# The scan phase's last tail issued inside the first pass of the attention phase

### What is the reference?

```python
h = layernorm(x) * (1 + ca) + sa                 # 16 sequences of 512 tokens, 256 wide
xz = h @ W_in.T; x_ssm, z = split(xz)            # 512 wide each
dt = softplus(x_ssm @ W_dt.T + b_dt)
y = selective_scan(x_ssm, A, B_mat, C_mat, dt)   # 16 states for each of 512 channels
y = (y + x_ssm * D) * silu(z)
x1 = x + ga * (y @ W_out.T) * sigmoid(gate)      # the tail begins here
h2 = layernorm(x1) * (1 + cb) + sb               # and ends here
for l in range(2):                               # the second phase, two layers
    q, k, v = split(shift(h2) @ wqkv[l])
    q, k = rotary(l2norm(q) * qs, l2norm(k) * ksc)
    h2 = h2 + local_attention(q, k, v) @ wo[l]
    a, g = split(layernorm(shift(h2)) @ w1[l] + b1[l])
    h2 = h2 + (a * gelu(g)) @ w2[l] + b2[l]
out = x1 + gb * h2
```

### What does the change do?

The list of steps that the scan phase issues leaves out the tail's steps of the last sequence. Each engine hands its tail functions to the second phase (`first.tail`), and the first pass of that phase calls them at places given in `FIRST_ORDER`, which is written anew. Buffers that the tail still reads (`w_out_t`, `x_t1`, `u1`, `ident`, `mean_mat`, `ln_eps`) are placed where the second phase's first pass writes nothing. In the second phase's bank table banks 4 and 6 are exchanged, so that the first pass leaves the two work banks 6 and 7 to the tail; their first users wait for the tail's last step. The loads of `w_1`, `w_2` and the three early spare pieces no longer wait for the tail's stores; those of the later pieces, `w_o` and the short vectors still do.

```diff
+LAST_U_AT, TAIL_AT = 137088, 194432
@@ class Banks, wait_free
+        else:
+            if bank in self.busy:
+                eng.wait_ge(*self.busy[bank])
@@ mixer_pass
+        w_out_t = tail_sb("w_out_t", [P, INNER_CHUNKS, DIM])
+        last_x_t = tail_sb("x_t1", [P, CHUNKS, SEQ])
+        ident = tail_sb("ident", [P, P])
+        mean_mat = tail_sb("mean_mat", [P, P])
+        ln_eps = tail_sb("ln_eps", [P, 1])
+        last_u = nc.alloc_sbuf_tensor_at("a_u1", [P, INNER_CHUNKS, SEQ], F32, offset=LAST_U_AT)
...
-                    if lead in leads and name in steps:
+                    if lead in leads and name in steps and not (name in TAIL_STEPS and i + lead == BATCH - 1):
...
+        first.banks_free = (h2_done.sem, h2_done.at(BATCH))
...
+            first.tail["PE"] = {"out": project_out, "mean2": mean_tail, "var2": var_tail}
+            first.tail["ACT"] = {"sq2": square_tail, "dev2": deviation_tail, "h2": modulate_tail}
+            first.tail["DVE"] = {"res": residual, "cen2": centre_tail, "xn2": normalise_tail}
@@ FIRST_ORDER
-pq:0 psq:0 pk:0 pss:0 pnorm:0 prate:0 vc:0 prot:0 v:0 psq:1 prate:1 padd:0 pss:1 pnorm:1 vc:1 pk:1 prot:1 v:1 pq:1
-hxload:0 padd:1 psq:2 pss:2 ptr:0 ptc:0 pnorm:2 vc:2 pq:2 pk:2 v:2 prot:2 ptr:1 prate:2 psq:3 padd:2 pq:3 pss:3
-ptc:1 prate:3 hxs:0 pnorm:3 ptc:2 vc:3 prot:3 v:3 padd:3 pk:3 ptc:3 pn:0.0 ptr:2 pn:0.1
+out:0 pq:0 pk:0 res:0 psq:0 pss:0 prate:0 pnorm:0 out:1 v:0 res:1 x1store:0 vc:0 prot:0 mean2:0 pk:1 pq:1 psq:1
+padd:0 cen2:0 sq2:0 pss:1 prate:1 var2:0 pnorm:1 v:1 dev2:0 vc:1 prot:1 padd:1 xn2:0 h2:0 h2store:0 hxload:0 ptr:0
+pq:2 pk:2 psq:2 pss:2 ptc:0 v:2 prate:2 pnorm:2 vc:2 prot:2 ptr:1 padd:2 pk:3 pq:3 psq:3 pss:3 ptc:1 prate:3 hxs:0
+pnorm:3 ptr:2 ptc:2 v:3 vc:3 prot:3 padd:3 ptc:3 pn:0.0 pn:0.1
@@ stack_pass
-        psum = Banks(banks_all, uses, uses_of(FIRST_PASS), SEQS, {f"y{i}": BATCH for i in range(2)})
+        psum = Banks(banks_all, uses, uses_of(FIRST_PASS), SEQS, {f"y{i}": BATCH for i in range(2)}, {6: first.banks_free, 7: first.banks_free})
...
+                    if i < 0 and name in tail:
+                        tail[name](BATCH - 1, 1, *at)
@@ load_first
                 sp.wait_ge(qkv_cut, len(qkv_loaded))
+                for n in early:
+                    load_spare(n)
+
+            def load_rest():
+
                 for stored, count in first.stored:
                     sp.wait_ge(stored, count)
...
-                for n in range(len(spare) - 1):
+                for n in late[:-1]:
                     load_spare(n)
                 load_w_o(0)
```

More of the change, by code:

```diff
@@ L8 @@
 from contextlib import ExitStack
+import math
 import numpy as np
@@ L69, with __init__ @@
 class Banks:
-    def __init__(self, tiles, uses, first, count, since):
+    def __init__(self, tiles, uses, first, count, since, busy):
         self.tiles, self.uses, self.first, self.count, self.since = tiles, uses, first, count, since
+        self.busy = busy
         self.at = {use[0]: n for n, use in enumerate(uses)}
@@ L144 @@
     -1: "out res x1store mean2 cen2 sq2 var2 dev2 xn2 h2 h2store"}
+TAIL_STEPS = MIXER_STEPS[-1].split()
 MIXER_LEAD = {step: lead for lead, steps in MIXER_STEPS.items() for step in steps.split()}
@@ L248, in mixer_pass @@
                      y_sum[0][:], y_sum[1][:], work[:, 0, :], work[:, 1, :]]
-        ident = sb("ident", [P, P])
-        mean_mat = sb("mean_mat", [P, P])
         pick = sb("pick", [P, STATES])
-        picks = sb("picks", [P, STATES, P], BF16)
         skip_mat = sb("skip_mat", [P, INNER_CHUNKS, P])
@@ L259, in mixer_pass @@
         w_bc_in = [sb(f"w_bc_in{i}", [P, CHUNKS, 2 * STATES]) for i in range(2)]
-        w_out_t = sb("w_out_t", [P, INNER_CHUNKS, DIM])
+        h_upper, h_lower = (sb(f"h_part{i}", [P, CHUNKS, SEQ]) for i in range(2))
+        picks = sb("picks", [P, STATES, P], BF16)
         neg_a = sb("neg_a", [P, INNER_CHUNKS, STATES])
@@ L263, in mixer_pass @@
         skip_d = sb("skip_d", [P, INNER_CHUNKS])
-        ln_eps = sb("ln_eps", [P, 1])
         half_cut = sb("half_cut", [P, 2, 1])
@@ L270, in mixer_pass, with tail_sb, keep_until @@
         token_shift = sb("token_shift", [P, TILES])
+        bc = sb("bc", [2 * STATES, SEQ])
+        bc_mid = sb("bc_mid", [2 * STATES, SEQ], BF16)
+        bc_parts = [sb(f"bc_parts{i}", [P, SEQ], BF16) for i in range(2)]
+        at_tail = TAIL_AT
+        def tail_sb(name, shape):
+            nonlocal at_tail
+            at_tail += 4 * math.prod(shape[1:])
+            return nc.alloc_sbuf_tensor_at("a_" + name, shape, F32, offset=at_tail - 4 * math.prod(shape[1:]), align_bytes=4)
+        def keep_until(at):
+            assert nc.sbuf_base <= at
+            if nc.sbuf_base < at:
+                sb(f"kept{at}", [P, (at - nc.sbuf_base) // 4])
+        w_out_t = tail_sb("w_out_t", [P, INNER_CHUNKS, DIM])
[4 more added lines that the diff above has]
+        last_u = nc.alloc_sbuf_tensor_at("a_u1", [P, INNER_CHUNKS, SEQ], F32, offset=LAST_U_AT)
         units = list(range(UNITS))
@@ L390, in mixer_pass @@
                       half_cut, skip_mat, signals, sems_cleared, (neg_mean, token_rate), load_first_x, first_statistics)
-        x_t = [sb(f"x_t{i}", [P, CHUNKS, SEQ]) for i in range(2)]
-        h_upper, h_lower = (sb(f"h_part{i}", [P, CHUNKS, SEQ]) for i in range(2))
+        x_t = [sb("x_t0", [P, CHUNKS, SEQ]), last_x_t]
         xs = [sb(f"xs{i}", [P, INNER_CHUNKS, SEQ]) for i in range(2)]
@@ L397, in mixer_pass @@
         dt = [sb(f"dt{i}", [P, INNER_CHUNKS, SEQ]) for i in range(2)]
[L398 to L401, removed]
+        u = [sb("u0", [P, INNER_CHUNKS, SEQ]), last_u]
+        c_wide = [sb("c_wide0", [P, GROUP, SEQ])]
+        keep_until(LAST_U_AT + 4 * INNER_CHUNKS * SEQ)
+        c_wide += [sb(f"c_wide{i}", [P, GROUP, SEQ]) for i in range(1, C_SLOTS)]
+        b_wide = [sb(f"b_wide{i}", [P, GROUP, SEQ]) for i in range(B_SLOTS)]
         decay = [sb(f"decay{i}", [P, GROUP, SEQ]) for i in range(DECAY_SLOTS)]
-        state = [sb(f"state{i}", [P, GROUP, SEQ]) for i in range(STATE_SLOTS)]
-        c_wide = [sb(f"c_wide{i}", [P, GROUP, SEQ]) for i in range(C_SLOTS)]
-        b_wide = [sb(f"b_wide{i}", [P, GROUP, SEQ]) for i in range(B_SLOTS)]
+        state = [sb(f"state{i}", [P, GROUP, SEQ]) for i in range(3)]
+        assert nc.sbuf_base == TAIL_AT
+        keep_until(-(-at_tail // 32) * 32)
+        state += [sb(f"state{i}", [P, GROUP, SEQ]) for i in range(3, STATE_SLOTS)]
         yv = u
@@ L483, in store_x1 @@
             def store_x1(s, slot, _):
[L484 to L488, removed]
                 wait(sp, x1_done, s, CHUNKS)
@@ L497, in _ @@
                           "h2store": store_h2})
+            for signal, per_pass in ((xs_full, INNER_CHUNKS), (z_full, INNER_CHUNKS), (bc_full, 1), (dt_full, INNER_CHUNKS)):
+                wait(sp, signal, BATCH - 1, per_pass)
+            wait(sp, h2_stored, 0, 1)
+            first.load(sp)
+            first.tail["SP"] = {"x1store": store_x1, "h2store": store_h2}
         @block.tensor
@@ L852 @@
 BANK_OF = """
[L853 to L857, removed]
+q_t3:4 k_t3:3 v3:0 s0_0_0:4 s0_0_1:3 s0_1_0:7 s0_1_1:2 s1_0_0:0 s1_0_1:1 s1_1_0:6 s1_1_1:5 wo0:3 k0:1 q0:4 wo1:0 v0:2
+v1:5 pt0_0:7 pt0_1:0 mean:0 s2_0_0:5 s2_0_1:3 pt1_0:3 pt1_1:1 pt1_2:6 pt1_3:7 q1:0 k1:4 v2:3 var:2 o0:6 s2_1_0:6
+s2_1_1:7 q_t0:2 k_t0:5 q2:0 o1:6 s3_0_0:2 s3_0_1:4 g0:7 a0:2 g1:3 a1:5 k2:1 s3_1_0:3 s3_1_1:5 g2:4 a2:7 q_t1:4 k_t1:5
+g3:2 a3:5 pt2_0:7 g4:1 a4:6 pt2_1:7 wd0:4 wd1:0 pt2_2:3 g5:5 pt2_3:7 k3:1 pt3_0:6 q3:6 pt3_1:7 pt3_2:3 pt3_3:2 q_t2:5
+k_t2:3 o2:6 o3:5 y0:1 y1:7
 """
@@ L869 @@
 FIRST_ORDER = """
-pq:0 psq:0 pk:0 pss:0 pnorm:0 prate:0 vc:0 prot:0 v:0 psq:1 prate:1 padd:0 pss:1 pnorm:1 vc:1 pk:1 prot:1 v:1 pq:1
-hxload:0 padd:1 psq:2 pss:2 ptr:0 ptc:0 pnorm:2 vc:2 pq:2 pk:2 v:2 prot:2 ptr:1 prate:2 psq:3 padd:2 pq:3 pss:3
-ptc:1 prate:3 hxs:0 pnorm:3 ptc:2 vc:3 prot:3 v:3 padd:3 pk:3 ptc:3 pn:0.0 ptr:2 pn:0.1
-"""
-FIRST_STEPS = [at for at in steps_of(FIRST_ORDER) if at in LEADING]
-FIRST_PASS = [LEADING[at] for at in FIRST_STEPS] + [step for at, step in LEADING.items() if at not in FIRST_STEPS]
+out:0 pq:0 pk:0 res:0 psq:0 pss:0 prate:0 pnorm:0 out:1 v:0 res:1 x1store:0 vc:0 prot:0 mean2:0 pk:1 pq:1 psq:1
+padd:0 cen2:0 sq2:0 pss:1 prate:1 var2:0 pnorm:1 v:1 dev2:0 vc:1 prot:1 padd:1 xn2:0 h2:0 h2store:0 hxload:0 ptr:0
+pq:2 pk:2 psq:2 pss:2 ptc:0 v:2 prate:2 pnorm:2 vc:2 prot:2 ptr:1 padd:2 pk:3 pq:3 psq:3 pss:3 ptc:1 prate:3 hxs:0
+pnorm:3 ptr:2 ptc:2 v:3 vc:3 prot:3 padd:3 ptc:3 pn:0.0 pn:0.1
+"""
+FIRST_STEPS = steps_of(FIRST_ORDER)
+FIRST_PASS = [LEADING.get(at, (at[0], -1, *at[1:])) for at in FIRST_STEPS if at in LEADING or at[0] in TAIL_STEPS]
+FIRST_PASS += [step for at, step in LEADING.items() if at not in FIRST_STEPS]
 TABLE_STEPS = [(name, k) for name, _, k, *_ in SCHEDULE if name in ("gelu", "exp", "prate", "dev")]
@@ L1174, in keys_of, with pipeline @@
             return (0, 2 * WINDOW) if w else (WINDOW, 2 * WINDOW)
```

(25 more changed lines are left out.)

### What did one profiled run look like?

How to read it: one execution, slowest core, us unless ns; L and a number is a source line. 1 busy time by engine, 2 the same in 40 slices (tenths; PEclk the granted TensorE clock), 3 DMA queues, 4 the chain that set the end, 5 groups by cost and what they waited for, 6 DMA issues and landing times.

```text
span 4135.6 us, 61076 instructions
## 1 busy us (share of the span) xinstructions
PE 3954.6 (96%) x19870; PEld 2681.6 (65%) x19870; DVE 3612.4 (87%) x6114; ACT 2746.1 (66%) x5896; POOL 2694.6 (65%) x1298
## 2 busy tenths in 40 slices
PE   7999999999999999769999999999999999999997
PEld 4444444444444444247888888888888888888885
DVE  4999999999999999778878888888888788888884
ACT  6677777777777776345666667676766666676764
POOL 3999999999999999754444535444444445353442
PEclk8999999999999999879999999999999999999998
DMA  3333333333333333241000000001020100001010
GB/s 105 118 123 123 123 123 123 123 123 123 123 123 123 123 123 117 93 139 42 16 32 16 27 21 21 27 20 63 21 79 22 42 22 32 32 25 38 21 37 26
DMA packets 119610, 295.11 MB, mean 71 GB/s; under 512 B 21288, under 2 KB 45664, under 8 KB 119296
## 3 DMA queue, kind: packets, MB, share of 16 engines
q1 hardware_dynamic: 117424, 291.15, 21.2%
q10 hardware_dynamic: 1872, 0.05, 0.0%
HBM read 248.52 MB, written 42.64 MB: 70 GB/s over the span
## 4 chain that ended last, share of the span: by engine, by line
PE 28%; DVE 16%; ACT 7%; issue 5%; POOL 1%; DVEq 0%; SPq 0%; DMA 0%; ACTq 0%; POOLq 0%
PE b_bank L1497 6%; PE b_bank L1348 6%; PE b_bank L1441 4%; PE b_bank L1427 3%; PE b_bank L1411 3%; ACT b_scores L1576 2%; PE b_bank L1400 2%; DVE b_scores L1810 2%; DVE b_qk_rot L1775 2%; PE b_bank L1476 2%; DVE b_qk L1759 2%; PE b_bank L1380 1%; DVE b_probs_t L1823 1%; DVE b_hn_part L1868 1%; ACT b_h_part L1649 1%
## 5 line engine op out<-in xcount | busy, mean ns | idle before, releaser
L824 POOL TENSOR_TENSOR a_state<-a_state,a_c_wide 128x1024 f32<-128x1024 f32 x512 | 1194.4, 2366 | 19.7 <-DVE a_state L766 19.7
L1706 POOL TENSOR_TENSOR b_scores<-b_scores,b_row_rate 128x1024 f32<-128x1024 f32 (+1 forms) x256 | 488.2, 1918 | 821.3 <-DVE b_row_rate L1827 821.3
L584 PE MATMUL a_y_sum<-a_state,a_ident 128*128 128x512 f32 x2048 | 951.4, 597 | 6.8 <-POOL a_state L824 6.8
L766 DVE TENSOR_TENSOR_SCAN a_state<-a_decay,a_slot 128x1024 f32<-128x1024 f32 x352 | 789.8, 2275 | 0.7
L584 PEld LDWEIGHTS a_y_sum<-a_state,a_ident 128*128 128x128 f32 x2048 | 387.3, 191 | 383.2 <-issue 316.7
L1348 PE MATMUL b_bank<-b_w_qkv,b_hx_part 128*128 128x512 f32 x2304 | 616.0, 408 | 18.6 <-DVE b_w_qkv L1922 8.5
L1679 POOL TENSOR_TENSOR b_by_cos<-b_qk,b_rotary 128x1024 f32<-128x1024 f32 x128 | 336.4, 2628 | 322.7 <-DVE b_qk L1759 320.6
L1576 ACT ACTIVATE b_scores<-b_scores,b_row_bias 128x256 f32<-128x256 f32 (+1 forms) x1024 | 480.4, 472 | 91.7 <-DVE b_row_bias L1816 91.6
L695 ACT ACTIVATE a_decay<-a_dt,a_neg_a 128x512 f32<-128x512 f32 x704 | 455.1, 712 | 114.3 <-DVE a_state L766 113.9
L1476 PE MATMUL b_bank<-b_hn_part,b_w 128*128 128x512 f32 x2112 | 512.6, 395 | 6.3 <-DVE b_hn_part L1730 6.2
L1348 PEld LDWEIGHTS b_bank<-b_w_qkv,b_hx_part 128*128 128x128 f32 x2304 | 422.9, 191 | 114.1 <-DVE b_probs_t L1823 9.9
(11 more groups left out here) (211 smaller groups left out, 6898.4 us busy)
## 6 DMA issues: line engine op xcount, KB each, us to landing
a_c_wide<-bc_rows SPq DMA_DIRECT2D x256, 512.0 KB, 3.8
a_b_wide<-bc_rows SPq DMA_DIRECT2D x80, 512.0 KB, 4.7
b_hx<-stack_rows SPq DMA_DIRECT2D x64, 256.0 KB, 3.9
b_x_res<-stack_rows SPq DMA_DIRECT2D x32, 512.0 KB, 3.3
a_xt<-in_L_attn_x SPq DMA_DIRECT2D x16, 512.0 KB, 5.4
x_rows<-a_x_t SPq DMA_DIRECT2D x16, 512.0 KB, 5.3
stack_rows<-a_h_t SPq DMA_DIRECT2D x16, 512.0 KB, 5.2
stack_rows<-b_xc SPq DMA_DIRECT2D x16, 512.0 KB, 2.9
```

The lines of the kernel that those rows point to most:

```text
L584: last = nc.tensor.matmul(y_sum[dd][:], ident[:], state[state_ring.slot[q]][:, i, :], start=False, stop=(j == GROUPS - 1 and i == GROUP - 1))
L766: nc.vector.tensor_tensor_scan(flat(h), flat(factor), flat(term), 0.0, ALU.mult, ALU.add).then_inc(scan_done.sem, 1)
L824: nc.gpsimd.tensor_tensor(h[:], h[:], c_wide[c_ring.slot[q // 2]][:], ALU.mult).then_inc(cmul_done.sem, 1)
L1706: nc.gpsimd.tensor_tensor(probs, probs, row_rate[:, w, at].unsqueeze(2).to_broadcast([P, 4, hi - lo]), ALU.mult)\
```

### How long did it take before?

| | before |
|---|---|
| time, median of 3 runs | 4133.51 us |
| the profiled execution's own time | 4137.37 us |
| its span | 4135.6 us |
| granted TensorE clock, mean | 0.983 |
| PE busy | 3954.6 us (96%) |
| DVE busy | 3612.4 us (87%) |
| ACT busy | 2746.1 us (66%) |
| POOL busy | 2694.6 us (65%) |
| PE busy in 1740 to 1760 us | 8.28 of 20.00 us |
| PE busy in 1800 to 1820 us | 7.46 of 20.00 us |
| PE busy in 1900 to 1920 us | 20.00 of 20.00 us |

### What was predicted before the run?

The prediction took only latency to bound the kernel where the change acts: sequence 15's serial tail. It summed 18.5 - 3.9 - 1.8 = 12.8 us (0.31%) to forecast 4120.7 us, range 4112 to 4130 us.

### What happened to the run time?

Change in run time: -0.34%.

The changed kernel takes 4119.64 us (median of 6 runs, 4118.05 to 4124.48) against 4134.05 us before (median of 6, 4132.74 to 4137.07): a ratio of 0.9966, with a 95% interval of 0.9956 to 0.9977. That is about 14 us, and the interval taken times 4134 us leaves 9.5 to 18.2 us.

The account below looks back on a forecast made before the run.

Parts of the forecast that it names:

- The cause of the gain: Between last gate and second phase: only latency bounds the kernel, as sequence 15's tail runs alone, one short operation after another.
- The size of the gross gain: Second phase's start: moving the tail past the block's end lets it begin at about 1737.1 us, 18.5 us earlier.
- the 0.79 us that had been kept for the handover: Between the two phases: this handover time was taken to remain after the tail's steps moved.
- Half of the output projection fits into the 3.6 us for which PE waits: Second phase's start: half the tail's output projection, about 3.6 us on PE, fits into PE's wait for the cut weights.
- DVE's four operations cost their whole 3.9 us: First pass: DVE is nearly full, so the tail's four operations there add their full 3.9 us.
- The premise, DVE busy for 18.86 of 20 us: First pass: DVE, busy for 18.86 of 20 us, was taken as nearly full, so added operations cost their whole time.
- The second half costs 1.8 us on PE, the two means nothing: Ahead of the first values projection: PE isn't full, so half of 3.6 us is charged, and nothing for the means.
- the end hangs on the phase's start, not on the tail: First pass's end: a DVE and GpSimd chain to weight stores and input rows at 1814.81 us follows the phase's start.
- The total charge of 5.7 us: First pass: the tail's work there, 3.9 us of DVE and 1.8 us of PE, sums to 5.7 us.
- The later pieces have slack if the tail ends within some 35 us: Later weight pieces: they wait for the tail's stores but have slack if the tail ends within some 35 us.
- the 4143 us that the prediction feared: First pass: in-order handovers delay DVE, ACT and weight loads, giving back 18.5 us and more; slower had chance 0.06.
- What is won by then stays won: After the first pass: PE is full, so what is won by the pass's end remains won.

### Why was the prediction right in size, and where its steps failed?

The prediction was 4120.7 us, in 4112 to 4130, with a gain of 12.8 us; 4119.64 us was measured, a gain of 14.4 us with an interval of 9.5 to 18.2. That the sum came so near was in part luck: two of its charges were wrong in opposite directions, as the steps below show.

**The cause of the gain, confirmed.** The tail of sequence 15, a chain of short operations with nothing beside it, kept the second phase back for 19.32 us after the last gate. With the tail issued inside the second phase's first pass the phase starts 0.30 us after the gate. With the tail put back, the phase's first loads with it, and the rest of the change kept, the kernel took 4133.85 us, the kernel before's 4133.28 us within 0.1%.

**The size of the gross gain, nearly right.** 18.5 us had been summed, 19.02 us came: the 0.79 us that had been kept for the handover between the phases shrank as well.

**"Half of the output projection fits into the 3.6 us for which PE waits", wrong, and the dearest step.** PE didn't only wait in those 3.6 us. It made 21 semaphore increments first, from 1755.7 to 1758.9 us in the kernel before, where they were out of sight because the cut of the weights took as long, and from 1734.4 to 1737.4 us in the changed kernel. So the tail's first matmul came 3.40 us into the phase, behind 4.43 us of idle PE, and ran at a granted clock of 0.56, mostly the lower level of 1.2 GHz; the q projection began 8.90 us into the phase instead of 3.56. With the increments moved to GpSimd alone, it began at 4.05 us, and the second sequence's input rows, whose issue ends the first pass, went out 5.93 us sooner after the last gate. With PE on time the step would have held. The Trainium skill, page "TensorE: Matmul & The Clock Gate", section "Part 1: The HAM clock gate (the "warmup" mystery)", says that the throttled clock is the default state and that activity releases it; by that rule an engine that has stood idle for long restarts slow. The trace agrees, with 0.56 after 4.43 us of idleness; after 1.21 us it was 1.00.

**"DVE's four operations cost their whole 3.9 us", wrong.** The kernel with the increments on GpSimd does all of the tail's work in the pass and needs 60.42 us from the phase's start to the input rows; the kernel with that work left out needs 59.63 us. So once PE is on time the tail's work adds 0.8 us net, on DVE, PE and ACT together. It is a net figure, because the tail also gives something back: its first 8 matmuls keep PE at work while the weights are cut, and the 12 matmuls of the first q projection then take 3.33 us, at a granted clock of 1.00. With the tail's work left out they take 5.08 us, behind 4.46 us of idle PE, and in the kernel before 5.46 us, behind 8.47 us. So what the tail's work takes by itself isn't measured; an estimate from these numbers, if the whole 1.75 us between 3.33 and 5.08 us reached the end of the pass, is some 2.5 us, still well below the 5.7 us that were charged.

The premise, DVE busy for 18.86 of 20 us, read busy time as need. Part of it was waiting inside an operation: the rotation's two operations take 3.49 us beside GpSimd's product over the same buffers and 1.29 us without it. DVE's busy time over the whole first pass is the third number of each of these rows of the windows view (behind PE's and its weight loads'), the kernel before first:

```profile
1755.64:1814.81 59.17, 32.15 (x134) 25.20 (x136) 42.85 (x46) 26.13 (x40) 30.59 (x12) 0.73 0.60 181
1734.31:1800.68 66.37, 42.58 (x148) 28.12 (x150) 40.81 (x50) 29.67 (x45) 30.07 (x12) 0.79 0.56 169
```

In the changed kernel it is 40.81 us where it was 42.85, with four operations more. The Trainium skill, page "SBUF — State Buffer", section "SBUF: two separate sides", says that DVE operations with two inputs in SBUF and GpSimd operations that read SBUF share a port pair under an exclusive lock: the one that starts first has it for its whole instruction, and the other blocks. The trace agrees: where both run, at the second tile of the kernel with the transposes moved, one of DVE's two operations takes 0.69 us and the other 2.88 us, beside a product of 2.90 us.

**"The second half costs 1.8 us on PE, the two means nothing", and "the end hangs on the phase's start, not on the tail": wrong for the means.** Both means stand in the chain of waits that leads to the input rows:

```profile
1751.41 1.88 PE a_work L532 x4
...
1758.20 2.38 PE a_work L532 x4
```

Behind the second of them, the mean of the squares, stood the first tile's transposes, and DVE was idle for 4.03 us before the second rotation. Moving the transposes ahead of it, with the v projection between them, won 1.98 us at the input rows. No run measured the 1.8 us by itself. The total charge of 5.7 us came near the 6.73 us measured by leaving the work out because the cost of the late PE, 5.93 us, which had no term, stood in for charges that weren't due.

**"The later pieces have slack if the tail ends within some 35 us", right.** The tail's last store was issued at 1769.87 us, 35.9 us after the gate. SyncE's queue had gone through the later pieces at about 1784.9 us, and the GpSimd step for which its next load waited ended at 1785.58 us, 0.7 us later. The stores ahead of the input rows had more room, since behind that load the queue waited for GpSimd once more:

```profile
1786.02 1.05 SPq L1308 DMA_DIRECT2D b_w_whole<-in_L_ffn_w  x2
1792.61 5.17 SPq L1301 DMA_DIRECT2D w_part<-b_probs_t  x6
```

That is another 5.5 us. How late the pieces could come before the time goes the other way, to the 4143 us that the prediction feared, no run shows.

**"What is won by then stays won", held in the main.** From the last gate to the end of the span it took 2399.28 us before and 2388.69 us after: of the 11.82 us at the input rows 10.6 arrive. It is one profiled execution of each, and the part behind the input rows isn't the same from one to the next: with the transposes moved, 1.98 us at the input rows were 4.65 us at the end (2384.04 us from the gate). So neither the 1.2 us that went missing nor the distance of the 10.6 us to the 14.4 us between the medians is explained. The improved orders show in the traces at the input rows (5.93 and 1.98 us sooner) but hardly in the medians, 3.1 us lower and 0.1 us higher; the intervals of 0.2 to 0.3% of 4134 us overlap, and whether either is a faster kernel stays open.

### What carries over to other kernels?

Where one phase ends in a serial tail and the next begins in idle engines, the tail's full length can be hidden, less what its work costs in the new place. Look at what an engine does before its first counted instruction, since semaphore set-up doesn't count as busy and hides behind any other wait. Before charging added work by an engine's busy share, ask how much of that share is the engine waiting for a neighbour inside an operation. And in an in-order queue place the other phase's steps behind those that free a buffer.

### What did the runs show of the hardware that was not expected?

Single semaphore increments have different prices on different engines: PE's 21 started over 3.0 us, 150 ns apart, and when GpSimd made 41 of them, this line of that kernel shows them over 3.1 us, 78 ns apart:

```profile
L1758 POOLq EVENT_SEMAPHORE  x41: 17/17/17, 1736.3 to 1739.4; - x41
```

They cost DVE one wait of 0.67 us there, and PE's clock nothing. On PE they cost more than their 3.0 us: its first step ran at a granted clock of 0.56 after a gap of 4.43 us, and at 1.00 after one of 1.21 us. So a start that was 3.24 us late became 4.85 us at the q projection and 5.9 us at the end of the pass.
